# Attend on merge-path slices, with node degrees counted by one-column products

## The edit

Attend gets the merge-path form (`Scored`, a subclass of `Merge`). GpSimd gathers quads of four edge tiles from both tables; VectorE scores a quad, ScalarE scales its rows in the ring, TensorE multiplies them by the selection matrices into PSUM. Beside each product a bf16 product of the upper halves of the selection matrix with a column of ones counts the edges of a node tile, also in PSUM; the reciprocals are made at the end of attend, and weigh no longer reads counts. h is subtracted in PSUM, and the gate's weights are changed to fit (the first half gets the second added). The sum x + bt2 is made in enter, on GpSimd, and stored in a table `xb` of its own; the zeros that enter writes remain, as relate uses the table of sums.

```diff
 # setup
+            dve.tensor_tensor(c["Wg"][:, 0, :], c["Wg"][:, 0, :], c["Wg"][:, 1, :], ALU.add)
 # enter: sync, gpsimd
+                if g := t.at(3):
+                    done(sp, xb_done, g)
+                    sp.dma_start(nodes(s["xb"], g), xb[0:g.parts, g.slot]).then_inc(xb_stored[g.slot], 16)
+                if g := t.at(1):
+                    pl.tensor_tensor(xb[0:g.parts, g.slot], x[0:g.parts, g.slot], over_q(c["bt2"], g.parts),
+                                     ALU.add).then_inc(xb_done, 1)
+class Scored(Merge):
+    QUADS = RING // Q
+    SIDE = 4
+    def gathers(self, pl):
+        for k in range(EG):
+            g = EG - 1 - k
+            if k >= self.QUADS:
+                over = Q * (g + self.QUADS)
+                gate = pl.value_load(self.c["gate"][0:1, over:over + 1], min_val=2, max_val=2 * SLICES)
+                pl.wait_ge(self.half_done, gate)
+            for q in range(Q):
+                pl.indirect_dma_start(out=self.ring[...], in_=self.table[:, :], ...)
+            if k >= self.SIDE:
+                pl.wait_ge(self.side_free, k + 1 - self.SIDE)
+            for q in range(Q):
+                pl.indirect_dma_start(out=self.side[...], in_=self.side_table[:, :], ...)
...
+    def score_quad(self, dve, k):
+        dve.wait_ge(self.rows_done, k + 1)
+        dve.tensor_tensor(self.z[:, :, :], self.rows(at, D), self.side[...], ALU.add).then_inc(self.side_free, 1)
+        dve.drain()
+        dve.wait_ge(self.att_done, k)
+        for q in range(Q):
+            last = dve.scalar_tensor_tensor(self.z2[:, q], self.z[:, q], 0.0, self.c["We2"][:, :], ALU.max, ALU.mult,
+                                            accum_out=self.score[:, q:q + 1])
+        last.then_inc(self.score_done, 1)
+    def scale_quad(self, act, k):
+        act.wait_ge(self.score_done, k + 1)
+        act.activation(self.att[:, :], self.score[:, :], ACT.Sigmoid, bias=self.c["be2"][:, 0:1]).then_inc(self.att_done, 1)
+        for q in range(Q):
+            rows = self.ring[:, bass.ds(at + q * 2 * D, D)]
+            last = act.activation(rows, rows, ACT.Copy, scale=self.att[:, q:q + 1])
+        last.then_inc(self.quad_done, 1)
+    def products(self, te, i):
...
+        te.wait_ge(self.quad_done, wanted)
+        for half in range(2):
+            te.wait_ge(self.pick_done, i * 2 + (half + 1))
+            for h in range(SPAN // 2):
+                k = half * (SPAN // 2) + h
+                te.matmul(self.degrees[:, bass.ds(tiles_of[k], 1)], self.pick[:, k].bitcast(BF16)[:, 1::2],
+                          self.c["one"][:, :], start=False, stop=False, skip_group_check=True)
+                last = te.matmul(self.sums[:, bass.ds(outs[k], P)], self.pick[:, k],
+                                 self.ring[:, bass.ds(offsets[k] * 2, D)], ...)
+            last.then_inc(self.half_done, 1)
+# attend, scalar: the node block's steps, in this order
+                if g := t.at(0):
+                    until(g)
+                if g := t.at(7):
+                    act.wait_ge(scale0_done, g.turn(4) + 1)
+                    normed(xo[:, g.slot(8)], df[:, g.slot(4)], 0, ..., ACT.Identity).then_inc(y_done, 1)
+                if g := t.at(0):
+                    done(act, m.agg_done, g)
+                    act.activation(d[:, g.slot(4)], q4(m.bank(g)), ACT.Copy).then_inc(m.agg_moved, 1)
+                if g := t.at(1):
+                    act.activation(hT[:, :], pT[:, :], ACT.Copy).then_inc(hT_done, 1)
+                if g := t.at(2):
+                    act.activation(gT[:, :], pg[:, :], ACT.Sigmoid, bias=c["bg"][:, 0:1]).then_inc(gT_done, 1)
+                if g := t.at(1):
+                    act.activation(dT[:, :], pT[:, :], ACT.Copy).then_inc(dT_done, 1)
+                if g := t.at(12):
+                    act.wait_ge(scale1_done, g.turn(4) + 1)
+                    normed(h1[:, g.slot(4)], xo[:, g.slot(8)], 0, ..., ACT.Relu).then_inc(h1_done, 1)
+# attend, tensor
+                if g := t.at(0):
+                    until(g)
+                    te.matmul(m.bank(g), c["minus"][:, :], h[:, g.slot(8)].rearrange("p q w -> p (q w)"), ...)
+                    m.clear(te, Block(g.n + 3, g.i, g.k + 3)).then_inc(m.agg_done, 1)
+                if g := t.at(2):
+                    te.matmul(pg[:, :], c["Wg"][:, 0, :], hT[:, :], start=True, stop=False)
+                    te.matmul(pg[:, :], c["Wg"][:, 1, :], dT[:, :], start=False, stop=True).then_inc(gate_done, 1)
+                if g := t.at(1):
+                    turned(te, pT, h, g.slot(8), c).then_inc(ht_done, 1)
+                if g := t.at(2):
+                    done(te, gT_done, g)
+                    for q in range(Q):
+                        last = te.transpose(pgt[:, q * P:(q + 1) * P], gT[:, q * P:(q + 1) * P], c["ident"][:, :])
+                if g := t.at(1):
+                    turned(te, pT, d, g.slot(4), c).then_inc(dt_done, 1)
...
+            dve.tensor_scalar(c["rdt"][:, :], m.degrees[:, 0:ET], 1.0, None, ALU.max)
+            dve.reciprocal(c["rdt"][:, :], c["rdt"][:, :])
 # weigh
-            sp.dma_start(c["rdt"][:, 0:N // P], counts, allow_slow_non_contiguous=True).then_inc(deg_in, 16)
-            act.wait_ge(deg_done, 2)
```

More of the change, by code:

```diff
@@ L453, in enter_phase @@
         hq = ph.sb("hq", [P, U, Q, D])
+        xb = ph.sb("xb", [P, U, Q, D])
         sums = ph.sb("sums", [P, 2, Q, 6])
@@ L464, in enter_phase @@
         stored = ph.sems("stored", U)
+        xb_stored = ph.sems("xb_stored", U)
+        xb_done = ph.sem("xb_done")
         cleared = ph.sem("cleared")
@@ L491, in body @@
                     free(sp, h0_done, g, U)
+                    free(sp, xb_done, g, U)
                     sp.dma_start(x[0:g.parts, g.slot], nodes(a["x"], g)).then_inc(loaded[g.slot], 16)
@@ L504, in _ @@
                 sp.wait_ge(stored[k], 32 * len(range(k, NG, U)))
+                sp.wait_ge(xb_stored[k], 16 * len(range(k, NG, U)))
         def stats(dve, g, k, tile, passed):
@@ L562, in body @@
                     deviation(g, 0)
+                if g := t.at(1):
+                    landed(pl, loaded, g)
+                    drained(pl, xb_stored, g)
+                    pl.tensor_tensor(xb[0:g.parts, g.slot], x[0:g.parts, g.slot], over_q(c["bt2"], g.parts),
+                                     ALU.add).then_inc(xb_done, 1)
                 if g := t.at(6):
@@ L1105, in _ @@
         layer.order(te, lambda t: layer.edges_tensor(te, t), lambda t: tensor_step(te, t))
[L1108 to L1217, removed]
-                sp.dma_start(nodes(s["r1"], g), nd.xo[0:g.parts, g.slot, :, 0:D]).then_inc(nd.stored[g.slot], 16)
-        run_layer(layer, nd, block, (hn_done, ht_done), store, (tensor_step, scalar_step, vector_step), 2)
@@ L1282, in _ @@
             sp.wait_ge(stored, 64)
-            for k in range(2):
-                sp.dma_start(c["routes"][0:1, :, k, :], s["rtab"][k:k + 1, 0:SLICES * SPAN]
+            for k, kind in enumerate((0, 1, 3)):
+                sp.dma_start(c["routes"][0:1, :, k, :], s["rtab"][kind:kind + 1, 0:SLICES * SPAN]
                              .rearrange("k (j h) -> k j h", h=SPAN)).then_inc(rows_in, 16)
@@ L1288, in _ @@
             sp.dma_start(n8[:, :], by_slice[3:4, :, SPAN - 1], allow_slow_non_contiguous=True).then_inc(rows_in, 16)
-            sp.wait_ge(rows_in, 64)
+            sp.wait_ge(rows_in, 80)
         @block.gpsimd
@@ L1311, in _ @@
             dve.memset(c["blank"][:, :], 0.0)
+            dve.memset(c["one"][:, :], 1.0)
+            dve.tensor_scalar(c["minus"][:, :], c["ident"][:, :], -1.0, None, ALU.mult)
+            dve.tensor_copy(c["qidx"][:, :].rearrange("p (g q) -> p g q", q=Q), c["lists"][:, 1, EMORE - EG:EMORE, :])
             dve.tensor_copy(c["gidx"][:, :].rearrange("p (g q) -> p g q", q=Q), c["lists"][:, 0, EMORE - EG:EMORE, :])
@@ L1355, in _ @@
             last.then_inc(near_done, 1)
-            dve.wait_ge(rows_in, 64)
+            dve.wait_ge(rows_in, 80)
             dve.tensor_copy(n8f[:, :], n8[:, :]).then_inc(n8_done, 1)
             dve.tensor_scalar(c["far"][:, :], t8[:, :], -1.0, float(ET - 1), ALU.mult, ALU.add)
+            dve.drain()
+            dve.tensor_scalar(t8[:, :], t8[:, :], 2, None, ALU.arith_shift_right)
+            dve.drain()
+            dve.tensor_scalar(c["quads"][:, :], t8[:, :], -1.0, float(EG), ALU.mult, ALU.add)
             dve.wait_ge(n8_spread, 1)
@@ L1453, with __init__ @@
 class Merge:
-    def __init__(self, ph, c, table, weighted=False):
+    def __init__(self, ph, c, table, weighted=False, ring=True):
         self.ph, self.c, self.table, self.weighted = ph, c, table, weighted
-        self.ring = ph.sb("ring", [P, RING * D])
+        self.ring = ph.sb("ring", [P, RING * D]) if ring else None
         self.pick = ph.sb("pick", [P, SPAN, P])
@@ L1670, in scaled_sums, with attend_layer, _, body @@
     return last
+def attend_layer(nc, a, c, s):
+    with Phase(nc, "attend") as ph:
```

(175 more changed lines are left out.)

108 lines of the change are left out of this document (97 added, 11 removed).

## The program it belongs to

```python
h = relu(ln(x @ W1 + b1, g1, bt1))
ef = concat([h[row], h[col]], axis=1)
w = sigmoid(relu(ef @ We1 + be1) @ We2 + be2)[:, 0]
aggr = segment_sum(w[:, None] * h[row], col, n)
gate = sigmoid(concat([h, aggr], -1) @ Wg + bg)
x = x + ln(gate * aggr + (1 - gate) * h, g2, bt2)
# layers 2 and 3: segment sums divided by max(deg, 1), deg = edges per destination
```

## Baseline

| what | value |
|---|---|
| time before, median of 3 (lowest to highest) | 6099.84 us (6097.34 to 6106.78) |
| the profiled execution's own time | 6103.65 us |
| its span | 6101.9 us |
| busy PE, DVE, ACT, POOL | 3864.9, 3730.2, 2406.6, 3634.3 us |
| mean granted TensorE clock | 0.81 |
| HBM read, written | 467.77, 360.11 MB |

### One profiled run, no edit

The page is one execution under the profiler, slowest core; times in us unless marked ns, Lnnn a source line. Parts: engine busy times, 40 slices in busy tenths (PEclk is TensorE's granted clock), DMA queues, the critical chain, the costliest instruction groups (busy, mean ns, idle before and its releaser), DMA issues. The chain is left out here.

```text
span 6101.9 us, 100647 instructions
## 1 busy us (share of the span) xinstructions
PE 3864.9 (63%) x18860; PEld 2816.5 (46%) x18861; DVE 3730.2 (61%) x11376; ACT 2406.6 (39%) x5930; POOL 3634.3 (60%) x3636
## 2 busy tenths in 40 slices
PE   1998133333333332665668999997556669888887
PEld 1888122222222221554556777775445535444444
DVE  3988266776777675766662333332666557777676
ACT  1999134344344442443333333332211124343333
POOL 2554677777777773433555222343746767777776
PEclk9999567676666666887878999999666689899888
DMA  3776245445445455444445444443666524444444
GB/s 68 263 273 243 86 140 150 133 150 153 130 143 152 126 130 89 128 133 128 133 115 144 125 127 123 133 129 86 132 119 128 111 73 131 114 123 117 114 109 105
DMA packets 909685, 809.57 MB, mean 133 GB/s; under 512 B 145622, under 2 KB 729101, under 8 KB 909214
## 3 DMA queue, kind: packets, MB, share of 16 engines
q1 hardware_dynamic: 769886, 568.71, 32.9%
q0 software_dynamic: 109664, 216.26, 14.5%
q10 hardware_dynamic: 29664, 20.26, 1.9%
HBM read 467.77 MB, written 360.11 MB: 136 GB/s over the span
## 5 line engine op out<-in xcount | busy, mean ns | idle before, releaser
L859 PE MATMUL relate_pm<-relate_mk,const_Wrel 128*128 128x512 f32 x1616 | 759.8, 626 | 93.4 <-DVE relate_mk L765 93.4
L1486 POOL DMA_INDIRECT norm_ring<-t_h,const_gidx x391 | 390.9, 1000 | 628.8 <-PE norm_sums L1539 471.4
L834 PE MATMUL attend_pr<-const_ident,attend_run 128*128 128x128 f32 x400 | 100.5, 399 | 1042.0 <-DVE attend_run L777 1042.0
L1486 POOL DMA_INDIRECT weigh_ring<-t_h,const_gidx x391 | 378.9, 969 | 491.1 <-PE weigh_sums L1539 295.4
L1486 POOL DMA_INDIRECT close_ring<-t_mix,const_gidx x391 | 393.5, 1006 | 302.6 <-PE close_sums L1539 118.6
L722 POOL DMA_INDIRECT relate_got<-t_state,relate_gi x416 | 479.1, 1152 | 149.7 <-issue 123.2
L834 PEld LDWEIGHTS attend_pr<-const_ident,attend_run 128*128 128x128 f32 x400 | 64.5, 198 | 1066.7 <-DVE attend_run L777 916.7
L765 DVE SCALAR_TENSOR_TENSOR relate_mk<-relate_marks,relate_ehT 128x512 f32<-128x512 uint8 x808 | 500.2, 688 | 62.2 <-ACT relate_ehT L822 43.4
L859 PEld LDWEIGHTS relate_pm<-relate_mk,const_Wrel 128*128 128x128 f32 x1616 | 318.0, 202 | 466.6 <-issue 302.2
L722 POOL DMA_INDIRECT attend_got<-t_node,attend_gi x416 | 428.3, 1030 | 161.2 <-issue 156.7
L734 POOL DMA_INDIRECT t_sums<-relate_row,relate_si x392 | 449.3, 1146 | 122.8 <-issue 118.2
(11 more groups left out here) (292 smaller groups left out, 10094.8 us busy)
## 6 DMA issues: line engine op xcount, KB each, us to landing
t_node<-enter_hp SPq DMA_DIRECT2D x97, 512.0 KB
t_state<-close_xo SPq DMA_DIRECT2D x97, 260.0 KB
relate_x<-t_state SPq DMA_DIRECT2D x97, 260.0 KB
t_sums<-const_zeros SPq DMA_DIRECT2D x97, 258.0 KB
attend_ag<-t_sums SPq DMA_DIRECT2D x97, 258.0 KB
relate_ag<-t_sums SPq DMA_DIRECT2D x97, 258.0 KB
enter_x<-in_x_dram SPq DMA_DIRECT2D x97, 256.0 KB
t_nodeq<-enter_hq SPq DMA_DIRECT2D x97, 256.0 KB
```

The lines of the kernel that those rows point to most:

```text
L834: last = te.transpose(self.pr[g.half % len(self.pr)][:, q * P:(q + 1) * P], self.run[:, g.half, q * P:(q + 1) * P], self.c["ident"][:, :])
L859: te.matmul(self.pm[g.half % len(self.pm)][:, :], self.c["Wrel"][:, r, :], self.mk[:, r % self.MK], start=r == 0, stop=r == self.R - 1).th ...
L1486: pl.indirect_dma_start(out=self.ring[:, (t % RING) * D:(t % RING + 1) * D], out_offset=None, in_=self.table[:, :], in_offset=bass.Indirec ...
```

## Measured

The kernel now needs 1.4% more time.

The kernel became slower: 6187.4 us (median of four, 6181.85 to 6188.94) against 6101.49 us before (also a median of four), a ratio of 1.0139 (95% interval 1.0121 to 1.0156), or 86 us more, where 200 us less had been forecast. The profiled execution took 6181.85 us, with a span of 6180.0 us, 78 us more than the span before. TensorE is busy 4416.3 us in it, VectorE 3533.4, ScalarE 2403.5, GpSimd 3287.4; the mean granted clock is 0.82.

The account below looks back on a forecast made before the run. GpSimd's transfers were taken to bound attend before; after, TensorE's pipeline step, with GpSimd only at the dense end. Attend 170 us less, weigh 60 less, enter 30 more: minus 200 us, so 5,900 us, range 5,700 to 6,090.

Parts of the forecast that it names:

- a way to the other side: Attend: in-order chain from scaling back to scaling takes 17 us a block; attend some 1,840 us, kernel near 6,200; slower 0.16.
- GpSimd before: Attend before the change: bound by GpSimd's indirect transfers, 1.35 us each, stage some 1,710 us.
- The step that failed: Attend, 80 node blocks outside the dense end: TensorE about 11.5 us a block, 13.5 us with register loads and scaled-row wait.
- 80 blocks of 13.5 us: Attend outside the dense end: the pipeline's step binds on 80 node blocks, put at 1,090 us together.
- VectorE at about 12 us a block: Attend's node blocks: VectorE has about 12 us a block, at 0.69 us for each wide operation.
- The dense end: Attend, low node numbers with most edges: GpSimd bounds about 41 quads at about 10.9 us each, 450 us.
- Weigh 60 us less: Weigh: no longer fetches 50,000 single counts before ScalarE starts, about 60 us less.
- Enter 30 us more: Enter: a store and a GpSimd addition for each group, beside busy ScalarE and DMA engines at 0.78, 30 us more.
- a forecast of 1,540: Attend after the change: 1,090 us for 80 blocks plus 450 us for the dense end, 170 us less than before.

## Afterwards

### Why the prediction was wrong

The forecast was 5,900 us with a range of 5,700 to 6,090; 6187.4 us were measured, against 6101.5 us before. The forecast also had a way to the other side, with too small a chance: a chain from the scaling of the rows through products, gate and transposes back to the scaling takes 17 us a block, attend some 1,840 us, the kernel near 6,200 us. Its figures came out, its reason only in part: with ScalarE's work taken off that chain the kernel gained 17 and 20 us. That its figures came so close is partly luck.

**The main cause.** Attend is no longer bound by GpSimd's transfers but, in most blocks, by TensorE's in-order stream, and that stream is longer than what it replaced: 16.9 us a node block, of which a new slice's counting and sum products take 5.2 us at half the clock; its register loads come on top. Two runs show it. With the products that count edges left out the kernel took 6039.0 us, 57 us less than the kernel before instead of 86 more. With all products kept and TensorE given three products of zeros at the end of each step, where it had stood idle, its granted clock rose from 0.69 to 0.85 (800 to 2000 us) and the kernel took 6081.3 us, 15 us less than the kernel before (a single run). The count by one-column products thus costs more than the whole loss, and the low clock behind each wait costs about 100 us; the two overlap, as the counting products run at the low clock.

**GpSimd before: right.** It was taken as the bound of attend before, at 1.35 us a transfer. After, the scatters are gone and it waited 652 of 1,200 us for VectorE to free its buffers. Attend before was put at 1,710 us and had taken 1745.7.

**The step that failed: TensorE's work and waits of "about 11.5 us, with register loads and the wait for the scaled rows 13.5 us" a block.** It measured 17.0 us in a common block with a new slice, and 82 blocks from 650 to 2000 us took 16.5 us each. The terms: products and counting were put at 2.9 and 1 us and took 5.2; the subtraction was put at 1.4 us, with 1.4 us left in the sum for the clear and the wait for the sigmoid, and the three took 3.7; gate and transposes at 4.8 and took 4.0; register loads and the last wait were put at 2 us and took 4.1. The sum products' price came from weigh, at a higher granted clock (0.81 there, 0.69 in attend), and the counting product's was an estimate with no row behind it: without counting products a slice's products took 3.73 us, with them 5.26, and at the lower clock level in both cases 3.49 and 5.22. The clock is the missing idea: in every common block a gap of some 4 us stands ahead of the largest group of products, which then ran at a granted clock of 0.50. (80 blocks of 13.5 us are also 1,080 us, not the 1,090 of the sum, which changes nothing.)

**The idle gap was then read wrongly, too.** The waits named ScalarE (310 of 1,200 us), and taking its work off the path, by making the stage's output rows h1 earlier and by scoring and scaling one block ahead, gained only 17 and 20 us. Behind the named wait lay two others: with the rows scaled one block ahead TensorE still stood idle 319 us before the products, 162 us of it with nothing outside to wait for, while it did its own register work for a slice (24 registers in 1.62 us and the rest), and 157 us for VectorE's selection matrices. Loading the 24 registers twice in that kernel, both loads used, cost 98 us more.

**VectorE at about 12 us a block: its busy time put too high, its lateness left out.** It was busy 657 of 1,200 us, 657/71 = 9.3 us a block, but it also runs register loops between its instructions and makes the row scales of four blocks at a time. In 13 of TensorE's 61 waits before the products (148 of 347 us) the rows came late because VectorE had scored them late, and ScalarE had waited 94 us for those scores. With work scaled one block ahead and no counting (5955.4 us) TensorE waited 311 of 1,200 us for VectorE's selection matrices.

**The dense end: nearly right in sum, right in cause for less than half of it.** 450 us were given to GpSimd there; from 2000 us to the end of attend it took 478 us. Until 2188 us GpSimd still waited for VectorE now and then; from there to its last gather at 2390 us it did not rest, and VectorE waited 60.5 us for gathered rows. The last 88 us emptied the pipeline.

**Weigh 60 us less: half.** It fell by 32 us. **Enter 30 us more: nothing.** ScalarE set its pace before and after, and the transfers, now at 0.94 of the DMA engines' time, still fitted.

With attend, 1,845.9 us stand against a forecast of 1,540: 278 us of the 306 belong to the blocks up to 2000 us, 28 to the dense end.

What stays open: how much of the block would go if VectorE were never late, as no run made its work shorter; scoring one block ahead only moved its lateness from the scores to the selection matrices. The second register load, too, counted in about six tenths of its length only.

### What to carry to other kernels

Taking the bound off one engine by moving its work into another's in-order step needs that step written out in order, at the clock that the stage grants, with the register loads and the waits inside it; a price from a stage with a higher granted clock (here 0.81 against 0.69) is too low. A wait that the profile pins on another engine may hide the waiting engine's own control work and a third engine's lateness behind it, and then removing the named one gains little (here 17 and 20 us of 310). A side result that looks nearly free, such as a count by a one-column product, still pays a weight load (145 ns each here) and its place in the queue for every tile.

### What the runs showed of the hardware that was not expected

- A product of one column with 128x128 bf16 weights is far from free: a slice's eight added 5.26 - 3.73 = 1.5 us of busy time, 0.19 us each, to sum products of 3.73/8 = 0.47 us with 128 columns in f32; at the lower clock level in both cases it is 5.22 - 3.49 = 1.7 us, 0.22 us each.
- Added products of zeros, three in each step, raised the granted clock of attend's stretch from 800 to 2000 us from 0.69 to 0.85 and made the kernel 101 us faster (a single run).
- One load of 24 registers into TensorE's sequencer took 1.62 us; in the kernel that scales one block ahead the array stood still for 3.74 us around one such load, with nothing outside left to wait for.
- Enter's transfers went from 0.78 to 0.94 of the DMA engines' time (300 to 500 us) with no effect on its length (634.6 us up to the start of attend before, 632.4 after).
